# Three of eight relu slices of a final feed-forward on VectorE, and another order of the ready final steps

## The diff under test

VectorE takes slices 1, 3 and 5 of each group's eight relus, in two instructions: scale and bias from PSUM into `hid`, then a maximum with zero in place, behind a semaphore. The other five stay on ScalarE in one instruction. The clock model holds a ScalarE relu for 0.45 us (0.35 before) and a VectorE take for 0.65 us (0.6 before). Among ready final steps the later group goes first. The list of steps, and with it the order on all engines from the first final step on, is written anew by the model.

```diff
--- before.py
+++ after.py
@@ -1242,6 +1242,14 @@
 
 EARLY_FROM = GT // FT
 FINAL_STAT_TICKS = 2 * FT + 1
+
+VECTOR_HIDDEN = (1, 3, 5)
+
+
+def on_scalar(x):
+
+    return x[0] == "inner" or x[0] == "hidden" and x[2] not in VECTOR_HIDDEN
+
 
 ROWS_OF, TURNED_OF = (0, 0, 0, 1), (0, 1, 0, 2)
 
@@ -1480,7 +1488,7 @@
             if kind in ("turn", "inputs"):
                 done = self.hold("dve", self.hold("act", pe, 0.27), 0.33)
             else:
-                done = self.hold("act" if kind in ("hidden", "inner") else "dve", pe, 0.35 if kind == "hidden" else 0.6)
+                done = self.hold("act" if on_scalar(x) else "dve", pe, 0.45 if kind == "hidden" and on_scalar(x) else 0.65)
             self.final_banks[bank] = done
         self.done[x] = done
         if kind in ("chunk", "rows"):
@@ -1549,7 +1557,7 @@
             continue
         assert ready, [s[:1] for s in streams.values()]
         behind = chunks < LEAD + PACE * n_chunks * done / whole
-        wish = ["rows"] + finals + (["top", "main", "early"] if behind else ["main", "early", "top"])
+        wish = ["rows"] + finals[::-1] + (["top", "main", "early"] if behind else ["main", "early", "top"])
         now = clock.now["pe"]
         if out and out[-1][0] in NARROW and streams["main"] and streams["main"][0][0] in NARROW \
                 and ready["main"] <= now + TOGETHER:
@@ -1580,10 +1588,9 @@
     for x in steps:
         count[x[0]] = count.get(x[0], 0) + 1
         nth[x] = count[x[0]]
-    by_act = ("hidden", "inner")
     uses = [x for x in steps if x[0] in FINAL_TENSOR_TIME]
     use_at = {x: n + 1 for n, x in enumerate(uses)}
-    taken_at = {x: sum((y[0] in by_act) == (x[0] in by_act) for y in uses[:i + 1]) for i, x in enumerate(uses)}
+    taken_at = {x: sum(on_scalar(y) == on_scalar(x) for y in uses[:i + 1]) for i, x in enumerate(uses)}
     bank_of, before = {}, {}
     last_in, turn_of = {}, {}
     for x in uses:
@@ -1612,9 +1619,10 @@
                                 for name in ("ticks", "std_done", "xn_done"))
     last_split_high, last_split_low = sem("l_last_split_high"), sem("l_last_split_low")
     turned_high, s_high, stored = sem("l_turned_high"), sem("l_s_high"), sem("l_stored")
+    scaled = sem("l_scaled")
 
     def taken_from(eng, x):
-        eng.wait_ge(taken[x[0] in by_act], taken_at[x])
+        eng.wait_ge(taken[on_scalar(x)], taken_at[x])
 
     def used_by(eng, x):
 
@@ -1731,6 +1739,7 @@
             mm = pe.matmul(bank[:, 0:FTOK], sel[:, j, :], s_parts[TURNED_OF[f]][:, :], start=True, stop=True)
         elif kind == "inner":
             taken_from(pe, ("hidden", f, NE - 1))
+            taken_from(pe, ("hidden", f, VECTOR_HIDDEN[-1]))
             for j in range(NE):
                 lane = slice(DH * (j % 4), DH * (j % 4) + DH)
                 mm = pe.matmul(ps[lane, bank_of[step], 0:FTOK], w2[:, j, :], hid[ROWS_OF[f]][:, j, :], start=j < 4,
@@ -1780,7 +1789,7 @@
             free(act, TURNED_OF, f, "hidden", NE - 1)
             act.activation(s_parts[TURNED_OF[f]][:, :], ps[:, bank_of[step], 0:FTOK], ACT.Identity, bias=b_in[:, 0:1])\
                .then_inc(s_high, 1)
-        elif kind == "hidden":
+        elif kind == "hidden" and on_scalar(step):
             f, j = x
             used_by(act, step)
             if j == 0 and f == 0:
@@ -1859,6 +1868,19 @@
             dve.scalar_tensor_tensor(out=s_parts[TURNED_OF[f]][M:P, :], in0=ps[M:P, bank_of[step], 0:FTOK],
                                      scalar=b_in[M:P, 0:1], in1=s_parts[TURNED_OF[f]][M:P, :].bitcast(F32), op0=ALU.add,
                                      op1=ALU.subtract).then_inc(taken[False], 1)
+        elif kind == "hidden" and not on_scalar(step):
+            j = x[1]
+            used_by(dve, step)
+            if j == VECTOR_HIDDEN[0] and f == 0:
+
+                used_by(dve, ("proj", EARLY_FROM - 1, FT - 1))
+            elif j == VECTOR_HIDDEN[0]:
+                free(dve, ROWS_OF, f, "inner")
+            to = hid[ROWS_OF[f]][:, j, :]
+            dve.tensor_scalar(to, ps[:, bank_of[step], 0:FTOK], w1[:, j:j + 1], b1[:, j:j + 1], ALU.mult, ALU.add)\
+               .then_inc(scaled, 1)
+            dve.wait_ge(scaled, sum(not on_scalar(y) and y[0] == "hidden" for y in uses[:use_at[step]]))
+            dve.tensor_scalar(to, to, 0.0, None, ALU.max).then_inc(taken[False], 1)
         elif kind == "out":
             j = x[1]
             used_by(dve, step)
```

## What the kernel has to compute

```python
def ffn(x):                       # M = 64, INNER = 16
    s = jnp.einsum('btd,dm->btm', x, Win) + bin_
    h = jax.nn.relu(s[..., None] * W1 + b1)
    g = jnp.einsum('btmh,mh->btm', h, W2) + b2
    return jnp.einsum('btm,md->btd', g, Wout) + bout

x = x + 0.5 * ffn(_layernorm(x))
x = x + attn(_layernorm(x))       # qkv, rope, causal softmax, projection
x = x + 0.5 * ffn(_layernorm(x))
```

## Baseline

| | before |
|---|---|
| median of 3 runs | 652.99 us |
| profiled execution, its own time | 652.44 us |
| its span (slowest core, core 6) | 650.7 us |
| spans of the 8 cores | 642.7 to 650.7 us |
| mean granted TensorE clock, die 0 / die 1 | 0.939 / 0.936 |
| TensorE matmul busy | 574.6 us (88%) |
| VectorE busy | 426.1 us (65%) |
| ScalarE busy | 286.0 us (44%) |
| GpSimd busy | 254.7 us (39%) |

### Profiler output for the unedited kernel

One profiled execution on the slowest core, in us unless ns is written; L12 is line 12 of the kernel. 1 busy time (PEld: TensorE's weight loads), 2 busy tenths in 40 slices (PEclk: granted clock), 3 DMA queues, 4 the chain that ended last, 5 costly groups with the idle time before them and its releaser, 6 DMA issues.

```text
span 650.7 us, 9034 instructions; the slowest of 8 cores (642.7 to 650.7 us)
## 1 busy us (share of the span) xinstructions
PE 574.6 (88%) x3280; PEld 354.8 (55%) x3280; DVE 426.1 (65%) x1022; ACT 286.0 (44%) x612; POOL 254.7 (39%) x143
## 2 busy tenths in 40 slices
PE   1688989899798888988999999999999998989857
PEld 0434766667686664545456554556455544745443
DVE  4866788655553758887477696686676856553471
ACT  2515133321011114526656576466564683455434
POOL 0270440063361654606672566553574684000000
PEclk9967999999999978977999999999899997988677
DMA  7902053326148848994000960039200250000001
GB/s 193 308 34 65 18 161 99 128 65 189 54 130 212 185 137 192 192 206 106 18 1 1 230 160 1 0 70 244 77 1 2 64 181 0 1 1 33 33 2 64
DMA packets 56860, 62.75 MB, mean 96 GB/s; under 512 B 4304, under 2 KB 40144, under 8 KB 56752
## 3 DMA queue, kind: packets, MB, share of 16 engines
q1 hardware_dynamic: 56736, 61.79, 36.2%
q10 hardware_dynamic: 80, 0.39, 0.4%
HBM read 39.63 MB, written 22.64 MB: 96 GB/s over the span
## 4 chain that ended last, share of the span: by engine, by line
PE 63%; DVE 10%; DMA 8%; ACT 8%; SPq 6%; issue 3%; POOL 2%; ACTq 0%; POOLq 0%; DVEq 0%
PE ps L446 11%; PE ps L1109 10%; PE ps L1066 10%; PE ps L1092 10%; PE ps L1129 5%; SPq L940 4%; DMA s_q<-q_t 4%; PE ps L1711 3%; DMA k_t<-f_qk_parts 2%; DMA f_x_sb<-in_x 2%; ACT s_probs L1167 2%; PE ps L434 2%; PE ps L1074 2%; ACT s_hid L1791 2%; POOL f_products L361 2%
## 5 line engine op out<-in xcount | busy, mean ns | idle before, releaser
L1167 ACT ACTIVATE s_probs<-ps 128x512 f32<-128x512 f32 (+3 forms) x384 | 162.8, 502 | 88.3 <-PE ps L1092 84.8
L1194 DVE TENSOR_REDUCE s_chunk_max<-ps 128x1 f32<-128x512 f32 x192 | 126.8, 684 | 38.6 <-PE ps L1066 38.4
L1034 POOL TENSOR_TENSOR s_sums<-s_probs 128x2048 f32<-128x2048 f32 (+1 forms) x26 | 111.3, 4281 | 81.9 <-ACT s_probs L1167 46.2
L1066 PE MATMUL ps<-s_k,s_q 96*128 96x512 f32 (+1 forms) x320 | 122.3, 437 | 7.6 <-ACT s_probs L1167 3.9
L1092 PE MATMUL ps<-s_q,s_k 106*128 106x512 f32 (+3 forms) x384 | 121.3, 383 | 7.0 <-ACT s_probs L1167 6.0
L446 PE MATMUL ps<-f_w_mm,f_xt 128*128 128x512 f32 x480 | 119.3, 403 | 3.5 <-DVE f_xt L594 3.5
L361 POOL TENSOR_TENSOR f_products<-f_qkv,f_rope 128x512 f32<-128x512 f32 x48 | 60.6, 1290 | 123.6 <-DVE f_qkv L624 120.8
L446 PEld LDWEIGHTS ps<-f_w_mm,f_xt 128*128 128x128 f32 x480 | 90.7, 192 | 24.9 <-DVE f_xt L594 5.1
L1066 PEld LDWEIGHTS ps<-s_k,s_q 96*128 96x128 f32 x320 | 61.3, 199 | 54.1 <-ACT s_probs L1167 16.6
L1191 DVE CUSTOM_DVE_ANT_0 ps<-ps,s_masks_bf 128x256 f32<-128x256 f32 (+1 forms) x128 | 70.9, 563 | 30.2 <-PE ps L1066 29.9
L1092 PEld LDWEIGHTS ps<-s_q,s_k 106*128 106x128 f32 x384 | 69.4, 193 | 36.1 <-ACT s_probs L1167 21.5
(11 more groups left out here) (98 smaller groups left out, 665.9 us busy)
## 6 DMA issues: line engine op xcount, KB each, us to landing
s_k<-k_t SPq DMA_DIRECT2D x21, 512.0 KB, 11.1
k_t<-f_qk_parts SPq DMA_DIRECT2D x32, 256.0 KB, 3.3
s_q<-q_t SPq DMA_DIRECT2D x21, 256.0 KB, 13.2
q_t<-f_qk_parts SPq DMA_DIRECT2D x16, 256.0 KB, 2.9
v_all<-f_qkv SPq DMA_DIRECT2D x4, 1024.0 KB, 4.9
s_v<-v_all SPq DMA_DIRECT2D x8, 512.0 KB, 13.5
f_x_sb<-in_x SPq DMA_DIRECT2D x3, 1024.0 KB, 8.2
f_qkv<-in_w_qkv SPq DMA_DIRECT2D x4, 768.0 KB, 13.7
```

The lines of the kernel that those rows point to most:

```text
L1034: eng.tensor_tensor(out, source, probs[:, tile_at[x] % PROB_SLOTS, :, c0:], ALU.add)\
L1066: mm = pe.matmul(bank[:, 0:width], q_sb[a][0:3 * DH, h, row:row + P], k_sb[a][0:3 * DH, h, GTOK * c:GTOK * c + width], start=True, stop=True)
L1167: act.activation(probs[:, tile % PROB_SLOTS, h, c0:GTOK], ps[:, bank_of["st", hg, g, t, h], c0:GTOK], ACT.Exp)\
L1194: dve.tensor_reduce(largest, scores, AX_X, ALU.max).then_inc(max_free, 1)
```

## Expected

After 600 us the bound was taken to move from step order to VectorE (617 to 627), then ScalarE (633 to 640). Gains of 3.5 + 2.8 + 0.7 = 7 us gave 646 us, range 640.5 to 652.

## Timing with the edit

New time over old: 0.9933, so faster.

The change makes the kernel a little faster: the ratio of its time to that of the kernel before is 0.9933, with a 95% interval from 0.9903 to 0.9962. On the 652.99 us of before that is 4.4 us less (2.5 to 6.3). The median after is 648.79 us of 7 runs; in some executions the cores of one die run slower, at a lower granted clock, and the ratio leaves these out. The profiled execution after took 647.32 us, with a span of 645.6 us on its slowest core, core 6 again.

The account below looks back on a forecast made before the run.

Parts of the forecast that it names:

- Last relus: Last stretch: 16 relus taking 7.52 us become ten on ScalarE beside six on VectorE, saving some 2.8 us.
- Order: Behind attention: last two projections go in early, second group's inner and output steps fill TensorE's gap under statistics; 3.5 us gained.
- The bound that the prediction put on this step: Last two projections: operands ready about 607 to 610 instead of 615.6 us, a gain of at most 6 us.
- First group's relus under attention: Under attention: the first group's relus, split between ScalarE and VectorE, give 0.7 us.
- The way it would turn slower: VectorE: two-pass relus before reciprocals and sums hold TensorE's inner step, about 657 us; chance of over 2% slower 0.03.

## Review

### Why the prediction was wrong, though the time lay in its range

The main cause of the gain is the order of steps behind attention. The new list lets TensorE do the last two groups' projections before most of the second group's hidden steps and before its inner and output steps, so that VectorE's statistics of the last two groups start sooner. With this part alone, all relus on ScalarE and the order under attention as before, the ratio was 0.9909 (0.9878 to 0.9939) and the time from the first projection to the last output sum fell from 102.5 to 99.6 us. The whole change stands at 0.9933 (0.9903 to 0.9962), 4.4 us of the 652.99, where 7 us had been forecast. The time lay in the range given, and the direction held; half of the forecast gain was to come from relus on VectorE, and no run shows that half.

**Last relus, forecast 2.8 us: the step that failed.** The prediction took 16 relus in 7.52 us and set ten on ScalarE (4.7 us) beside six on VectorE (4.5 us), as if the stretch were the longer of two rows of work. Slices were costed nearly right, at 0.54 and 0.29 us and one every 0.78 us. But the two rows do not run side by side from end to end. In the change the stretch grew from 7.9 to 8.6 us. With the old order and the relus split, where no output product stands between the relus, it fell by only 0.7 us (7.9 to 7.2). There VectorE's six slices ran back to back for 4.8 us, but they began 1.1 us into the stretch, behind the first relu on ScalarE, and the last three relus on ScalarE ended 1.4 us behind them, since their matmuls had waited for VectorE's banks. Leaving VectorE's second pass out of that kernel brought the stretch to 6.2 us, still not 4.7. In the change itself leaving it out brought 8.6 only to 8.2 us; there the order of TensorE's steps binds.

**Order, forecast 3.5 us: near in size, by another way than said.** The prediction's reason was that the second group's inner and output steps would fill TensorE's gap while VectorE works on the statistics, with that group's output sums among them. The stretch from attention's end to the first statistics did shrink, from 15.7 to 10.7 us with the new order behind attention alone. But only hidden steps ran under the statistics: TensorE was busy there for 1.9 of 7.1 us, for 1.1 before. The inner step came behind the last norm, in a stretch that grew from 6.5 to 7.0 us, and the two output products and their sums came between the last relus, whose stretch grew from 7.9 to 9.5 us with every relu still on ScalarE. What was left of the 5.0 us is 2.9 us. With the whole new order and all relus on ScalarE the time fell by 3.1 us (102.5 to 99.4), with a ratio of 0.9922 (0.9861 to 0.9983), but 1.5 of these 3.1 us lie in the last stretch, at a higher clock. The bound that the prediction put on this step was also added up wrongly: operands ready at 610 instead of 615.6 give up to 6 us, at 607 they would give 8.6.

What the prediction left out is that the new list also reorders the steps under attention. In the change attention ends 5.7 us sooner, in part by its clock, in part since fewer final steps run beside it, and these steps come back behind it. That half alone, with the old order behind attention, made the kernel slower, 1.0101 (1.0068 to 1.0135).

**First group's relus under attention, forecast 0.7 us: not confirmed.** At a granted clock of 1.00 the attention stretch took 51.5 us with the split and 51.8 with the relus on ScalarE, in the same order, which is 0.3 us. At 0.94 it took 53.8 us on one core with the split and 55.2 on three without, and how much of that the split made is not shown.

**The way it would turn slower was real, and the order avoided it.** The prediction named relus on VectorE that stand by the reciprocals and hold TensorE. With the old order and the split this happened: one slice of the second group stood behind four reciprocals, TensorE waited 4.06 us, and the ratio was 1.0077 (1.0035 to 1.0119). The new list puts the second group's slices behind the reciprocals. So in this kernel the split is safe only with the new order, and even there what it adds cannot be told from zero in the times. In the traces it costs 1.6 us in the statistics (7.1 to 8.7) and gives 0.9 us in the last relus (9.5 to 8.6).

**Clock, not in the sum.** The last inner step, outputs and sums took 5.6 us for 7.4: TensorE's granted clock there was 1.00 on five of eight cores (5.6 us) and 0.85 on the other three (7.0 us), against 0.77 to 0.80 before. So up to 1.8 of the 5.0 us by which the profiled execution was shorter from the first projection on (102.5 to 97.5) come from a term that the prediction did not have, and in so far it was luck that the time came near the forecast. With the new order and the relus on ScalarE the clock there was 1.00 on five cores as well (5.9 us), with the new order behind attention alone 0.79 to 0.83 and 7.3 us. Why it was granted, and how much of the 4.4 us another execution might not grant, stays open.

### What to carry to other kernels

Moving work to an idle engine shortens a stretch only if that engine's place in its own order is free at that time and if no other step stands in TensorE's order between the pieces; read the waits around each piece, not the sum of each engine's busy time. When an order is made by a list, ask of every step that moves ahead what now stands behind it, and where that will be paid. A change of the list should be judged with its two halves apart: the half under attention cost time alone (1.0101), and beside the other half it cost none that the times resolve.

### What the runs showed of the hardware

- A VectorE instruction that reads 128x256 fp32 from PSUM with a scale and a bias per partition took 0.54 us, while the one that reads PSUM and one SBUF tensor of that shape took 0.42 us. The prediction had costed the first like the second, at 0.42 us.
- TensorE's granted clock differs between the cores of one execution and shapes whole stretches. With the new order and all relus on ScalarE, the attention stretch took 51.8 to 51.9 us at 1.00, 55.2 at 0.94 and up to 55.9 at 0.91, for the same instructions. The two levels behind such means are 1.2 and 2.4 GHz: the same row of 16 narrow matmuls of that stretch took 1.92 us at a granted 1.00 on core 0 of this kernel and 3.44 us at 0.52 on core 0 of the change. The Trainium skill, in TensorE: Matmul & The Clock Gate, section "What's actually happening", says that the clock gate passes half or all of the pulses, by how busy the engine has been. By that rule, the trace agrees with the two levels. Why cores with the same work were granted different means stays open.
